# An eight-core state-space mixer: VectorE's decay-gram product behind the four operations on y in even steps

## The chip, the cores and the metric

The program runs on all 8 NeuronCores of one Trainium2 chip. Each core takes 128 of the 1024 tokens (half of one of the four sequences of 256), plus the 128 tokens in front of them. The cores exchange nothing. The time is that of the slowest core, in device microseconds (us), and lower is better. In this text TensorE is PE, VectorE is DVE, ScalarE is ACT, GpSimd is POOL and SyncE is SP, as in the rows of the profile.

## What is computed

A layer norm, then a Mamba-2 mixer with 128 heads of 64 channels in 8 groups, and beside it a feed-forward block whose result gates the mixer:

```python
xn = layernorm(x)
z  = xn @ in_proj_w.T                  # gate, x, B, C, dt
xBC = silu(causal_conv4(xBC) + conv_b)
dt  = softplus(dt + dt_bias); Adt = -exp(A_log) * dt
# within a stretch of tokens i >= j of one head h in group g:
# y[i] = sum_j (C[i].B[j]) * exp(cum[i] - cum[j]) * dt[j] * x[j]  +  D[h] * x[i]
y = y * silu(gate)
y = y * rsqrt(mean(y*y over the group) + 1e-5) * norm_w
s = y @ out_proj_w.T
g = silu(ffn(xn))
out = x + s * g
```

The dot products C.B of a group are its *gram*. The factors exp(cum[i] - cum[j]) of its 16 heads are the *decay*. Their product, head by head, is the matrix that TensorE multiplies with dt * x.

## The kernel before

**Tiling.** The 8192 channels are 16 units of 512 (8 heads each), and two units make a group. Channels of x and B, C are held as channels by tokens while they are convolved, and as tokens by channels from then on. Weights come as items of 128x1024 f32 (512 KB). Each is loaded by SP's queue into one of 7 buffers (`w_raw`), rounded to fp32r by ACT (`w_hi`, L402), and the rest is formed by POOL (`w_lo`, L317, raw minus hi). PE multiplies hi*hi, hi*lo and lo*hi.

**Steps.** A step s works on three units at once: unit a = s is projected (`p_x`, L895) and convolved (L615), unit b = s-1 is gated (`p_g`, L912), transposed and multiplied with its decay matrices (`p_y_prev` L966, `p_y_own` L977), and unit c = s-2 gets its y put together and goes through the output projection (`p_o`, L926). Steps come in pairs, one group per pair. An even step projects B and C of a new group too.

**Order.** Nothing schedules: each engine runs a list of instructions written out by hand, step by step, in one function per engine, and waits on semaphores. So every instruction stands behind the one in front of it on its engine.

**The operation that is moved.** `decayed_gram(u)` (L630) multiplies 8 heads of decay (128x1024) with the gram (`gm`, 128x128, repeated) in place. Both inputs lie in SBUF. It waits for `decay` (ACT's exponentials of the group) and `gram_done`. Its result is read by `from_own(u)` (L977), near the end of PE's step. In odd steps it stands behind `x_dt_prev`; there the group is new. In even steps it is unit b's, the second unit of a group, and its two inputs have been there for most of a step.

**The four operations on y.** `scale_prev` (L652, PSUM times a row), `add_own` (L660), `add_prev` (L667) and `gated` (L673) put y of unit c together, one behind the other. Behind the last, `y_done` releases three things: PE's transposes of y (`y_transposes`, L947, into `p_t`), PE's gate projection of the next unit into `p_g` (it overwrites what `gated` reads), and ACT's squares. Behind the transposes ACT writes `y_hi` (L429), and then DVE writes `y_lo` (L679).

**PE's even step**: project B and C, project x half 0, transposes of y, gate (12 matmuls, 6 for each of two weight items), project x half 1, transposes of x (these wait for ACT's silu and for `y_lo`), output projection, transposes, `from_prev`, feed-forward, `from_own`.

**POOL** runs `w_lo` after `w_lo`, in the order of the items, with one tiny `y_rstd` per pair and the loads of the feed-forward weights (`ffn_w`, L329, issued from POOL's own queue) between them.

Of the kernel before, what the change touches and what calls it, by code (L numbers as in the profile page):

```python
# [95 lines left out]
def block_of(u, p):  # L96

    return BLOCKS * (u // 2) + 1 + 2 * (u % 2) + p
# [8 lines left out]
def build(nc, x_in, w_items, prev_flag, conv_w, conv_b, dt_bias, a_log, d_in, norm_w,  # L107
          gate_t, up_t, down_t, gate_s, up_s, down_s, out):
    with ExitStack() as keep:
# [142 lines left out]
        with nc.Block() as block:  # L252
# [345 lines left out]
            def _(dve):  # L598
# [8 lines left out]
                def conv(m):  # L607

                    dve.wait_ge(tap0, 2 * (m + 1))
                    for s in range(1, TAPS):  # L610
                        for t, (src, dst, col) in enumerate(block_parts(m)):
                            if s > 1:
                                dve.wait_ge(taps, 6 * m + 2 * (s - 2) + t + 1)
                            n = dst.shape[1]
                            dve.scalar_tensor_tensor(dst[:, s:], src[:, 0:n - s], cw[:, col, TAPS - 1 - s:TAPS - s],  # L615
                                                     dst[:, s:], ALU.mult, ALU.add).then_inc(taps, 1)

                def grams(g):
                    dve.wait_ge(gram_mm, g + 1)
                    after(dve, yp_mm, 2 * g)  # L620
                    after(dve, m_done, 2 * g)
                    dve.tensor_copy(gp[:, :], pbc[:, 0:OWN])
                    dve.tensor_tensor(gm[:, :], pbc[:, OWN:2 * OWN], mask[:, :], ALU.mult).then_inc(gram_done, 1)

                def decayed_gram(u):
                    g = u // 2
                    part = lm[g % 2][:, u % 2 * HPU:(u % 2 + 1) * HPU, :]
                    dve.wait_ge(decay, g + 1)
                    dve.wait_ge(gram_done, g + 1)
                    dve.tensor_tensor(part, part, gm[:, :].unsqueeze(1).broadcast_to([P, HPU, OWN]),  # L630
                                      ALU.mult).then_inc(m_done, 1)

                def x_dt_prev(u):
                    dve.wait_ge(xt_mm, 2 * u + 1)
                    after(dve, yp_mm, u)
                    dve.tensor_tensor(by_head(xsp[:, :]), by_head(pt[:, :]), heads(dprev, u), ALU.mult).then_inc(xsp_done, 1)  # L636

                def x_dt_own(u):
                    dve.wait_ge(xt_mm, 2 * u + 2)
                    after(dve, yo_mm, u)  # L640
                    dve.tensor_tensor(by_head(xso[:, :]), by_head(pt[:, :]), heads(dt[:, 1, :], u),
                                      ALU.mult).then_inc(xso_done, 1)

                def skip(u):
                    after(dve, y_sum, u)
                    dve.wait_ge(xt_mm, 2 * u + 2)
                    dve.tensor_tensor(by_head(dx[:, :]), by_head(pt[:, :]), heads(d_row, u), ALU.mult).then_inc(dx_done, 1)

                def scale_prev(u):

                    dve.wait_ge(yp_mm, u + 1)
                    dve.tensor_tensor(by_head(pyp[:, :]), by_head(pyp[:, :]), heads(ecum, u), ALU.mult).then_inc(y_scaled, 1)  # L652

                def add_own(u):

                    dve.wait_ge(yo_mm, u + 1)
                    dve.wait_ge(dx_done, u + 1)
                    after(dve, yt_mm, u - 1)
                    after(dve, sq_done, u - 1)
                    dve.tensor_tensor(y[u % 2][:, :], pyo[:, :], dx[:, :], ALU.add).then_inc(y_sum, 1)  # L660

                def add_prev(u):

                    dst = y[u % 2][:, :]
                    dve.wait_ge(y_scaled, u + 1)
                    dve.wait_ge(y_sum, u + 1)
                    dve.tensor_tensor(dst, pyp[:, :], dst, ALU.add).then_inc(y_whole, 1)  # L667

                def gated(u):
                    dst = y[u % 2][:, :]  # L670
                    dve.wait_ge(y_whole, u + 1)
                    dve.wait_ge(gate_silu, u + 1)
                    dve.tensor_tensor(dst, pg[:, :], dst, ALU.mult).then_inc(y_done, 1)  # L673

                def y_low(u):
                    dve.wait_ge(yh_done, u + 1)
                    for t in range(UT):
                        at = u * UT + t
                        last = dve.scalar_tensor_tensor(yl[:, t, :], pt[:, t * P:(t + 1) * P], nw[:, at:at + 1],  # L679
                                                        yh[:, t, :].bitcast(F32), ALU.mult, ALU.subtract)  # L680
                    last.then_inc(yl_done, 1)
# [123 lines left out]
                for s in range(1, UNITS):  # L805
                    a, b, c = s, s - 1, s - 2
                    if s % 2 == 0:
                        decayed_gram(b)
                        scale_prev(c)
                        add_own(c)  # L810
                        add_prev(c)
                        gated(c)
                        y_low(c)
                        conv(BLOCKS * (a // 2))
                        x_dt_prev(b)
                        conv(block_of(a, 0))
                        x_dt_own(b)
                        conv(block_of(a, 1))
                        skip(b)
                        ffn(s - FFN_FROM)  # L820
                    else:
                        if c >= 0:
                            scale_prev(c)
                            add_own(c)
                            add_prev(c)
                            gated(c)
                        conv(block_of(a, 0))
                        grams(b // 2)
                        if c >= 0:
                            y_low(c)  # L830
                        if c >= 1:
                            y_variance(c // 2)
                        x_dt_prev(b)
                        if s == 1:
                            decayed_gram(0)
                        if s > 1:
                            decayed_gram(b)
                        ffn(s - FFN_FROM)
                        x_dt_own(b)
                        conv(block_of(a, 1))  # L840
                        skip(b)
                        if c >= 1:
                            add_group(c // 2)

                s, b, c = UNITS, UNITS - 1, UNITS - 2
# [319 lines left out]
```

## Time and profile before

| what | value |
|---|---|
| time, median of 3 runs | 357.12 us (356.31 to 357.76) |
| the profiled execution | 357.19 us |
| its slowest core, core 2 | span 355.6 us |
| spans of cores 0 to 7 | 353.7, 347.7, 355.6, 348.5, 344.1, 354.1, 353.8, 351.3 us |
| busy in core 2's span | PE 85%, DVE 72%, ACT 78%, POOL 75% |

The time lies 1.6 us above the span of the slowest core (357.19 - 355.6). Rows are of core 2 unless they say otherwise. A row of the timeline gives the start in us from the span's start, the duration in us, the engine, the line, the operation, what it writes and reads, and in brackets how long the engine had been idle and what ended that. Durations on PE overlap: a matmul of 0.28 us is followed by the next 0.12 us later. In the middle of the span a pair of steps takes 37.8 us; step 12 begins near 251 us.

### The profile page before, as it was taken

What the parts mean: (1) busy time and instruction counts of PE and PEld (TensorE: products, weight loads), DVE (VectorE), ACT (ScalarE), POOL (GpSimd) and SP (SyncE); (2) the same over time, 40 slices, a digit from 0 to 9 for tenths busy, and PEclk for the clock granted to TensorE, in tenths of its full rate; (3) what the DMA queues carried; (4) which work ended last, traced back from release to release, by engine and by line L of the source; (5) the groups of instructions that cost most, each with busy time, mean ns of one, the idle gap of its engine ahead of it and who ended that gap; (6) DMA issues with size and microseconds to landing.
All of it is one profiled execution on the core that took longest, in us unless ns stands there. A gap on an engine that the chain in (4) does not pass through costs nothing.

```text
span 355.6 us, 7654 instructions; the slowest of 8 cores (344.1 to 355.6 us)
## 1 busy us (share of the span) xinstructions
PE 301.8 (85%) x2246; PEld 259.8 (73%) x2246; DVE 257.0 (72%) x517; ACT 276.4 (78%) x508; POOL 265.7 (75%) x133
## 2 busy tenths in 40 slices
PE   0628689799999999999999989998999889986764
PEld 0528678688887978878887868896889778874643
DVE  3423749297948898687959697788778895969663
ACT  0525699998869998897799798889888997975320
POOL 3004509997998969995999699986999599959500
PEclk9985999999999999999999999999999999999697
DMA  4996895699979996879969965976496757740000
GB/s 93 288 106 249 234 329 208 205 233 280 299 232 276 313 305 216 230 223 340 327 180 312 327 243 151 340 236 241 134 322 229 271 175 235 229 129 2 1 1 29
DMA packets 20920, 78.00 MB, mean 219 GB/s; under 512 B 2832, under 2 KB 4368, under 8 KB 19472
## 3 DMA queue, kind: packets, MB, share of 16 engines
q1 hardware_dynamic: 17856, 65.81, 59.6%
q0 software_dynamic: 1728, 11.01, 10.3%
q10 hardware_dynamic: 1296, 0.70, 1.6%
q8 instruction: 19, 0.31, 0.4%
q14 instruction: 21, 0.17, 0.2%
HBM read 77.18 MB, written 0.33 MB: 218 GB/s over the span
## 4 chain that ended last, share of the span: by engine, by line
PE 27%; DMA 21%; issue 16%; ACT 16%; DVE 11%; POOL 6%; SPq 2%; DVEq 1%; ACTq 1%; POOLq 0%
DMA w_raw<-in_w_items 18%; PE p_x L895 11%; ACT w_hi L402 6%; POOL w_lo L317 5%; PE p_o L926 4%; PE p_g L912 4%; DMA ffn_w<-in_up_t 3%; DVE decay L630 3%; ACT L421 3%; ACT decay L444 2%; ACT y_hi L429 2%; PE p_t L947 2%; PE p_bc L1007 2%; PE p_y_own L977 2%; PE p_t L940 1%
## 5 line engine op out<-in xcount | busy, mean ns | idle before, releaser
L317 POOL TENSOR_TENSOR w_lo<-w_raw,w_hi 128x1024 fp32r<-128x1024 f32 x101 | 252.9, 2532 | 65.3 <-ACT w_hi L402 65.1
L402 ACT ACTIVATE w_hi<-w_raw 128x1024 fp32r<-128x1024 f32 (+1 forms) x105 | 107.4, 1055 | 20.0 <-DMA w_raw<-in_w_items 19.8
L615 DVE SCALAR_TENSOR_TENSOR x_conv<-p_x,conv_cols,x_conv 128x255 f32<-128x255 f32 (+2 forms) x192 | 77.6, 474 | 14.3 <-ACT x_conv L413 13.9
L895 PE MATMUL p_x<-xn_hi,w_hi 128*128 128x256 f32 x256 | 74.7, 292 | 2.9 <-DVE x_conv L615 2.9
L895 PE MATMUL p_x<-xn_lo,w_hi 128*128 128x256 f32 x256 | 73.3, 286 | 0.0
L895 PE MATMUL p_x<-xn_hi,w_lo 128*128 128x256 f32 x256 | 73.2, 286 | 0.0
L895 PEld LDWEIGHTS p_x<-xn_hi,w_hi 128*128 128x128 f32 x256 | 50.0, 195 | 4.0 <-issue 3.2
L895 PEld LDWEIGHTS p_x<-xn_lo,w_hi 128*128 128x128 f32 x256 | 50.0, 195 | 0.3
L895 PEld LDWEIGHTS p_x<-xn_hi,w_lo 128*128 128x128 f32 x256 | 49.9, 195 | 0.0
L444 ACT ACTIVATE decay<-decay,cum 128x128 f32<-128x128 f32 x128 | 38.4, 396 | 3.3 <-DMA decay<-cum_rows_dram 3.3
L630 DVE TENSOR_TENSOR decay<-decay,gram_own 128x1024 f32<-128x1024 f32 x16 | 38.6, 2412 | 0.4 <-ACT decay L450 0.4
L679 DVE SCALAR_TENSOR_TENSOR y_lo<-p_t,norm_w_cols,y_hi 128x128 fp32r<-128x128 f32 x64 | 18.0, 344 | 28.4 <-ACT y_hi L429 28.2
L429 ACT ACTIVATE y_hi<-p_t,norm_w_cols 128x128 fp32r<-128x128 f32 x64 | 18.2, 368 | 25.4 <-PE p_t L947 25.4
L413 ACT ACTIVATE x_conv<-p_x,conv_bias,conv_cols 128x256 f32<-128x256 f32 x64 | 32.5, 564 | 5.4 <-PE p_x L895 5.4
L926 PE MATMUL p_o<-w_hi,y_hi 128*128 128x512 f32 x64 | 27.0, 422 | 2.9 <-DVE y_lo L679 2.9
L912 PE MATMUL p_g<-w_hi,xn_hi 128*128 128x512 f32 x64 | 27.2, 426 | 1.7 <-POOL w_lo L317 1.7
L940 PE MATMUL p_t<-ident,x_conv 128*128 128x128 f32 x128 | 19.5, 275 | 7.4 <-DVE x_dt_prev L636 4.2
L926 PE MATMUL p_o<-w_lo,y_hi 128*128 128x512 f32 x64 | 25.8, 402 | 0.0
L912 PE MATMUL p_g<-w_lo,xn_hi 128*128 128x512 f32 x64 | 25.7, 402 | 0.0
L912 PE MATMUL p_g<-w_hi,xn_lo 128*128 128x512 f32 x64 | 25.7, 401 | 0.0
L926 PE MATMUL p_o<-w_hi,y_lo 128*128 128x512 f32 x64 | 25.5, 398 | 0.0
L977 PEld LDWEIGHTS p_y_own<-x_dt_own,decay 128*64 128x64 f32 x512 | 16.5, 138 | 12.1 <-issue 12.1
(125 smaller groups left out, 576.1 us busy)
## 6 DMA issues: line engine op xcount, KB each, us to landing
w_raw<-in_w_items SPq DMA_DIRECT2D x104, 512.0 KB, 7.3
decay<-cum_rows_dram SPq DMA_DIRECT2D x8, 1024.0 KB, 9.9
ffn_w<-in_gate_t POOLq DMA_DIRECT2D x4, 896.0 KB, 13.4
ffn_w<-in_up_t POOLq DMA_DIRECT2D x4, 896.0 KB, 9.7
ffn_w<-in_down_t POOLq DMA_DIRECT2D x3, 1024.0 KB, 9.5
ffn_scale<-in_gate_s SPq DMA_DIRECT2D x4, 224.0 KB, 13.3
ffn_scale<-in_up_s SPq DMA_DIRECT2D x4, 224.0 KB, 10.9
x_tok<-in_x SPq DMA_DIRECT2D x2, 256.0 KB, 3.9
```

The costliest lines, as they stand in the source:

```text
L317: pool.tensor_tensor(wlo[n % NSPLIT][:, cs], raw[n % NRAW][:, cs], whi[n % NSPLIT][:, cs].bitcast(F32), ALU.subtract).then_inc(lo_pool, 1)
L402: act.activation(whi[n % NSPLIT][:, cs], raw[n % NRAW][:, cs], ACT.Copy).then_inc(w_hi_done, 1)
L413: act.activation(dst, src, ACT.Identity, scale=cw[:, col, TAPS - 1:TAPS], bias=cb[:, col:col + 1]).then_inc(tap0, 1)
L429: last = act.activation(yh[:, t, :], pt[:, t * P:(t + 1) * P], ACT.Copy, scale=nw[:, at:at + 1])
L444: last = act.activation(lm[g % 2][:, h, :], lm[g % 2][:, h, :], ACT.Relu, bias=cum[:, at:at + 1], scale=-1.0)
L615: dve.scalar_tensor_tensor(dst[:, s:], src[:, 0:n - s], cw[:, col, TAPS - 1 - s:TAPS - s], dst[:, s:], ALU.mult, ALU.add).then_inc(taps, 1)
L630: dve.tensor_tensor(part, part, gm[:, :].unsqueeze(1).broadcast_to([P, HPU, OWN]), ALU.mult).then_inc(m_done, 1)
L895: last = pe.matmul(bank[:, t * T:t * T + n], w[:, ks], a[:, k, T - n:T], start=k == 0 and m == 0, stop=k == KH - 1 and m == 2)
L912: last = pe.matmul(pg[:, :], a[:, k, own], w[:, ws], start=k == 0 and m == 0, stop=k == KH - 1 and m == 2)
L926: last = pe.matmul(po[:, :], a[:, t, :], w[:, ws], start=u % 2 == 0 and t == 0 and m == 0, stop=u % 2 == 1 and t == UT - 1 and m == 2)
L940: last = pe.transpose(pt[:, t * P:(t + 1) * P], xc[u % 2][:, t, tokens], ident[:, :])
L977: last = pe.matmul(pyo[half, hs], lm[u // 2 % 2][:, u % 2 * HPU + h, half], xso[:, hs], start=True, stop=True)
```

## The change

In even steps DVE's list has `decayed_gram(b)` behind `gated(c)` and no longer in front of `scale_prev(c)`. Nothing is added or taken away; the odd steps and the last two steps stay as they are (step 16 has this order already).

```diff
                 for s in range(1, UNITS):
                     a, b, c = s, s - 1, s - 2
                     if s % 2 == 0:
-                        decayed_gram(b)
                         scale_prev(c)
                         add_own(c)
                         add_prev(c)
                         gated(c)
+                        decayed_gram(b)
                         y_low(c)
                         conv(BLOCKS * (a // 2))
                         x_dt_prev(b)
```

On DVE, at the change from step 11 to step 12, the list of the kernel before reads:

```order
L647 TENSOR_TENSOR d_x<-p_t,d_row 128x512
L704 SCALAR_TENSOR_TENSOR mixer_out<-p_o,y_rstd,mixer_out 128x512
L630 TENSOR_TENSOR decay<-decay,gram_own 128x1024
L652 TENSOR_TENSOR p_y_prev<-p_y_prev,exp_cum 128x512
L660 TENSOR_TENSOR y<-p_y_own,d_x 128x512
L667 TENSOR_TENSOR y<-p_y_prev,y 128x512
L673 TENSOR_TENSOR y<-p_g,y 128x512
L679 SCALAR_TENSOR_TENSOR y_lo<-p_t,norm_w_cols,y_hi 128x128 x4
L615 SCALAR_TENSOR_TENSOR bc_conv<-p_bc,conv_cols,bc_conv 128x255
```

and the changed kernel's, at the same place:

```order
L647 TENSOR_TENSOR d_x<-p_t,d_row 128x512
L704 SCALAR_TENSOR_TENSOR mixer_out<-p_o,y_rstd,mixer_out 128x512
L652 TENSOR_TENSOR p_y_prev<-p_y_prev,exp_cum 128x512
L660 TENSOR_TENSOR y<-p_y_own,d_x 128x512
L667 TENSOR_TENSOR y<-p_y_prev,y 128x512
L673 TENSOR_TENSOR y<-p_g,y 128x512
L630 TENSOR_TENSOR decay<-decay,gram_own 128x1024
L679 SCALAR_TENSOR_TENSOR y_lo<-p_t,norm_w_cols,y_hi 128x128 x4
L615 SCALAR_TENSOR_TENSOR bc_conv<-p_bc,conv_cols,bc_conv 128x255
```

One row, L630, went from in front of the four rows on y to behind them, in each of the steps 2, 4, 6, 8, 10, 12 and 14. On POOL, whose list is the same in both kernels, the steps 11 and 12 read:

```order
L341 TENSOR_TENSOR y_rstd<-y_var_eps,minus_half 128x1
L317 TENSOR_TENSOR w_lo<-w_raw,w_hi 128x1024 x3
L329 DMA ffn_w<-in_down_t 128x2048
L317 TENSOR_TENSOR w_lo<-w_raw,w_hi 128x1024 x10
L341 TENSOR_TENSOR y_rstd<-y_var_eps,minus_half 128x1
```

Nothing moved there; DVE's product, at its old and at its new place, runs beside the three `w_lo` of the second row.

## Rows read from the trace of the kernel before

**Rows 1.** Waits, engine PE: who waited for whom, us in total, times, longest.

```profile
PE p_t L947 <- DVE y L673: 9.7, 8, 4.4
```

**Rows 2.** Timeline of DVE, steps 11 and 12 (start, duration, what).

```profile
243.21 3.36 DVE L630 TENSOR_TENSOR decay<-decay,gram_own 128x1024 f32<-128x1024 f32 x1
...
251.28 1.51 DVE L630 TENSOR_TENSOR decay<-decay,gram_own 128x1024 f32<-128x1024 f32 x1
252.71 0.69 DVE L652 TENSOR_TENSOR p_y_prev<-p_y_prev,exp_cum 128x512 f32<-128x512 f32 x1
...
254.96 0.69 DVE L673 TENSOR_TENSOR y<-p_g,y 128x512 f32<-128x512 f32 x1 [0.17 <-DVE y L667]
257.94 1.13 DVE L679 SCALAR_TENSOR_TENSOR y_lo<-p_t,norm_w_cols,y_hi 128x128 fp32r<-128x128 f32 x4 [2.29 <-ACT y_hi L429]
...
262.76 0.69 DVE L636 TENSOR_TENSOR x_dt_prev<-p_t,dt_prev 128x512 f32<-128x512 f32 x1 [1.74 <-PE p_t L940]
```

**Rows 3.** Timeline of PE, step 12.

```profile
254.71 0.28 PE L895 MATMUL p_x<-xn_lo,w_hi 128*128 128x256 f32 x1
254.83 0.28 PE L895 MATMUL p_x<-xn_hi,w_lo 128*128 128x256 f32 x1
255.91 0.63 PE L947 MATMUL p_t<-ident,y 128*128 128x128 f32 x4 [0.80 <-DVE y L673]
...
257.75 0.39 PE L912 MATMUL p_g<-w_hi,xn_hi 128*128 128x512 f32 x1
```

**Rows 4.** Timeline of PE, the transposes of y in steps 6, 8 and 14.

```profile
141.31 0.63 PE L947 MATMUL p_t<-ident,y 128*128 128x128 f32 x4 [0.84 <-DVE y L673]
...
179.72 0.63 PE L947 MATMUL p_t<-ident,y 128*128 128x128 f32 x4 [0.70 <-DVE y L673]
...
293.71 0.63 PE L947 MATMUL p_t<-ident,y 128*128 128x128 f32 x4 [0.80 <-DVE y L673]
```

**Rows 5.** Timeline of POOL, steps 11 and 12.

```profile
243.09 2.40 POOL L317 TENSOR_TENSOR w_lo<-w_raw,w_hi 128x1024 fp32r<-128x1024 f32 x1 [4.06 <-ACT w_hi L402]
...
251.67 3.39 POOL L317 TENSOR_TENSOR w_lo<-w_raw,w_hi 128x1024 fp32r<-128x1024 f32 x1
...
255.02 2.38 POOL L317 TENSOR_TENSOR w_lo<-w_raw,w_hi 128x1024 fp32r<-128x1024 f32 x1
257.35 0.60 POOL L329 DMA_DIRECT2D ffn_w<-in_down_t  x1
```

**Rows 6.** Timelines of DVE, then of POOL, step 8.

```profile
175.03 1.57 DVE L630 TENSOR_TENSOR decay<-decay,gram_own 128x1024 f32<-128x1024 f32 x1
...
175.48 3.40 POOL L317 TENSOR_TENSOR w_lo<-w_raw,w_hi 128x1024 fp32r<-128x1024 f32 x1
```

**Rows 7.** Timelines of POOL, then of PE, step 2: PE waits for a `w_lo`.

```profile
63.98 2.39 POOL L317 TENSOR_TENSOR w_lo<-w_raw,w_hi 128x1024 fp32r<-128x1024 f32 x1
...
66.52 0.47 PE L912 MATMUL p_g<-w_hi,xn_hi 128*128 128x512 f32 x1 [0.73 <-POOL w_lo L317]
```

**Rows 8.** Timelines of ACT, then of PE, step 4: PE waits for the silu.

```profile
108.79 0.64 ACT L421 ACTIVATE x_conv<-x_conv 128x512 f32<-128x512 f32 x1
...
109.69 0.63 PE L940 MATMUL p_t<-ident,x_conv 128*128 128x128 f32 x4 [0.86 <-ACT x_conv L421]
```

**Rows 9.** Timelines of ACT in step 8, and of PE there.

```profile
175.45 1.06 ACT L402 ACTIVATE w_hi<-w_raw 128x1024 fp32r<-128x1024 f32 x1 [2.00 <-DMA w_raw<-in_w_items]
...
183.37 0.66 ACT L421 ACTIVATE x_conv<-x_conv 128x512 f32<-128x512 f32 x1
...
185.80 0.60 PE L940 MATMUL p_t<-ident,x_conv 128*128 128x128 f32 x4
```

**Rows 10.** Core 7: timeline of PE in step 9, then stretches (last: PEclk, DMA share, GB/s).

```profile
200.65 0.63 PE L940 MATMUL p_t<-ident,x_conv 128*128 128x128 f32 x4 [1.18 <-DVE y_lo L679]
...
200.00:204.00 4.00, 2.78 (x15) 2.40 (x16) 3.32 (x6) 4.00 (x8) 2.78 (x2) 0.80 0.79 326
204.00:207.00 3.00, 3.00 (x11) 2.41 (x10) 3.00 (x7) 3.00 (x5) 3.00 (x2) 0.69 0.50 190
```

## The prediction

> **What bounds the kernel now.** I read the waits of TensorE first, then one even step on three engines side by side: VectorE, TensorE and GpSimd.
>
> In the waits, TensorE's transposes of y wait for VectorE's last operation on y 8 times, 9.7 us in total, the longest 4.4 us [rows 1]. The longest belongs to step 16, which keeps its order; the rest are near 0.8 us each, one in nearly every even step.
>
> In step 12 VectorE runs the decay product at 251.28 and then the four operations on y; the last starts at 254.96 and ends at 255.65 [rows 2]. TensorE's last matmul of the projection starts at 254.83. Matmuls of this kind follow each other at 0.12 us (254.71, 254.83), so the next could start at 254.95. It starts at 255.91 [rows 3]. So TensorE loses 0.96 us, which the row shows as 0.80 idle, because the matmul's modelled end reaches 0.16 us past the next start. I use this below: loss = idle + 0.16.
>
> From 255.91 on TensorE has no further wait in that step, and the next y transposes (step 13) follow their projection directly. So what TensorE gains there is passed on, unless something else is late.
>
> **The product at its old place.** It costs the chain of y 1.43 us: the first y operation starts at 252.71 and would start at 251.28. Everything on y moves that much: the last one ends at 254.22. From there to the transposes the row of before has 0.26 us (255.65 to 255.91), so they could start at 254.48, half a microsecond before TensorE is ready (254.95). The end of the projection is the next limit, and the gain of a step is 0.96, not 1.43.
>
> **What else could be late: GpSimd.** The gate projection behind the transposes takes its weights in two halves. The second half starts at 257.75 [rows 3] and needs a `w_lo` that ends at 257.40 (255.02 + 2.38) [rows 5]. In step 2, where TensorE did wait for one, it started at 66.52 behind an end at 66.37 (63.98 + 2.39), a hand-off of 0.15 [rows 7]. So before the change only 0.20 us is to spare here (257.75 - 257.40 - 0.15). If this `w_lo` did not move, the gain of a step would be 0.20 us and no more.
>
> It moves, because of where the decay product runs. Beside it, one `w_lo` takes 3.39 instead of 2.40 us [rows 5]: the two engines take turns. In the odd step `w_lo` starts at 243.09 and the product 0.12 later; the product ends at 246.57, 1.08 after that `w_lo` (245.49), and takes 3.36 us [rows 2, 5]. At its old place in step 12 it waits only for the rest of a `w_lo`, 0.4 us, takes 1.51, and the `w_lo` at 251.67 pays 1.0 us. This is the one ahead of the critical one.
>
> At the new place the product starts at 254.14 (0.08 before the last y operation ends, as the row at 252.71 against 251.28 + 1.51). The `w_lo` from 251.67, not stretched any more, lets the next start at 254.03 (2.36 later). So GpSimd is there first by 0.11 us, nearly the margin of the odd step (0.12), where GpSimd went first. Then:
> - The critical `w_lo` ends at 254.03 + 2.38 = 256.41, TensorE may use it at 256.56, and wants it at 257.75 - 0.96 = 256.79. It holds, by 0.23 us.
> - The product waits for it and ends at 256.41 + 1.08 = 257.49, after 3.35 us. VectorE pays 1.84 us more than before, beside other work: `y_lo` could not start before `y_hi` anyway. It starts at about 257.4, where before it was 257.94 after 2.29 us of idling, and `x_dt_prev`, due at 261.80, still has over 1 us of idle time in front of it (before: 1.74) [rows 2]. Cost nothing; without that cover it would be 1.84 us a step.
> - The 1.0 us that GpSimd pays falls on the `w_lo` behind the load of `ffn_w`, partly beneath that load's issue (0.60 us), and the load is issued about 1 us earlier, in step with TensorE. Nothing lost.
>
> The Trainium skill, SBUF — State Buffer, § Who interferes with whom, says that a VectorE instruction with two SBUF inputs and a GpSimd instruction that reads SBUF exclude each other, and that whoever issues first keeps the pair for its whole instruction. The 3.36 us of the odd step agree. By this rule a lead of any size suffices, and the steps 6 and 8 below go like step 12; it also speaks against this change, since the moved product now pays a whole `w_lo`.
>
> **The sum, step by step, on core 2.**
> - Step 2: 0. TensorE waits for `w_lo` right behind [rows 7].
> - Step 4: 0. TensorE has another wait of 0.86 us in the same step, for a silu of ScalarE, which does not hang on y [rows 8].
> - Step 6: 0.84 + 0.16 = 1.00 [rows 4].
> - Step 8: 0.70 + 0.16 = 0.86 [rows 4], less what ScalarE holds back. Its silu ends at 184.03, behind a wait of 2.00 us for a transfer [rows 9]. With 1.00 and 0.86 gained TensorE would come at 185.80 - 1.86 = 183.94; with the hand-off of 0.26 (109.69 against 109.43 in step 4 [rows 8]) the silu allows 184.29 if the transfer is no earlier. That takes 0.35: 0.51 is left.
> - Steps 10, 12 and 14: three of 0.96 [rows 3, 4] = 2.88. No transfer is waited for there.
>
> Together 4.39 us. In the steps 6 and 8 GpSimd's lead is smaller: in step 8 the product would start at 175.03 + 2.86 = 177.89, the critical `w_lo` at 175.48 + 2.36 = 177.84 [rows 6], 0.05 us ahead. No row has so small a lead. The bounds are the two orders: 1.00 and 0.51 if GpSimd is first, 0.20 each if VectorE is. I take GpSimd first, as 0.05 is nearer to the 0.12 at which it won than to any row in which it lost.
>
> The profiled execution took 357.19 us, so the forecast is 357.19 - 4.39 = 352.80. The median shown is 357.12, which is the same. The other slow cores (354.1, 353.8, 353.7) gain a similar sum, so core 2 stays the slowest.
>
> **The rivals.**
> - **The early steps give little.** VectorE is first in the steps 6 and 8 (0.20 each), or transfers, for which ScalarE already waits 2.00 us [rows 9], do not come sooner. Gain 2.88 + 0.40 = 3.28: 353.9. For it: the lead of 0.05. Against: nothing firm.
> - **VectorE is first everywhere.** The product then runs inside the critical `w_lo`, which ends at 257.40 as before, and each of five steps gains 0.20: 356.2. The wait on y is replaced by one on `w_lo`. For it: 0.11 us is a thin lead, and a start in the trace need not be the moment at which the memory is claimed. Against: the odd step, with the same lead.
> - **More than the sum.** Weight buffers come free earlier, the transfers follow, step 4 gives its 1.00 and step 8 its 0.35: 351.4.
> - **Slower.** The faster pace asks for the same bytes sooner. Where a weight comes late enough for TensorE to idle over 1 us, the granted clock falls. Core 7 shows it once: after 1.18 us of idling it was 0.80 and 0.69 in the next 4 and 3 us [rows 10], which loses 0.20 x 4 + 0.31 x 3 = 1.7 us, with 0.9 more for the idling itself (1.18 against the 0.3 usual there). At 2.6 us each, two such places eat the gain; with three on the slowest core the time is 352.8 + 7.8 = 360.6. Against it: core 2, the one with the latest transfers, shows no such place in the middle now.
>
> **How the numbers follow.** Forecast 352.8: 0.44 (by itself 352.3 to 353.4). Early steps give little, 353.9: 0.25. VectorE first everywhere, 356.2: 0.17. More than the sum, 351.4: 0.08. Slower, 360.6: 0.06. A measurement of this kernel can tell about 0.5% (1.8 us) from no change. So faster 0.44 + 0.25 + 0.08 = 0.77, same 0.17, slower 0.06. The range is 351.2 to 356.2: it holds the first two and the fourth case, and half of the third, whose centre is its upper end.
>
> **What would show each step.**
> - The idle time before the y transposes in the steps 4 to 14 is gone, and a y operation starts where the product did.
> - The product in even steps takes about 3.35 us. If it takes about 1.2 instead, VectorE was first; then the gate's second half waits for `w_lo` by some tenths.
> - The `w_lo` in front of the critical one takes 2.4 us, no longer 3.4.
> - A pair of steps takes 36.8 us from step 10 on (before 37.8).
> - `y_lo` starts with little or no idle time, `x_dt_prev` still idles.
>
> The prediction is wrong if TensorE finds a new wait of the same size in each even step, or if the transfers set the pace of the whole first half.

## The result, and the profile after

| | kernel before | changed kernel |
|---|---|---|
| median | 357.44 us (4 runs) | 352.13 us (4 runs: 351.21 to 355.24) |
| ratio to before | | 0.987 [0.9826, 0.9913] |
| the profiled execution | 357.19 us, core 2 slowest | 355.24 us, core 6 slowest |
| median span of the eight cores | 352.5 us | 347.1 us |

The change takes 5.3 us off the median (357.44 - 352.13). One of the four executions before the change (369.4 us) fell into a slower state, which some executions of any kernel on all eight cores show; without it the median before is 357.12 us and the gain 5.0 us, and all ratios here leave such executions out. The interval of the ratio stands for 3.1 to 6.2 us. The profiled execution of the changed kernel is the slowest of its four.

The waits of TensorE on its slowest core (who waited for whom, us in total, times, longest):

```profile
PE p_t L940 <- ACT x_conv L421: 6.1, 8, 2.4
...
PE p_t L947 <- DVE y L673: 4.9, 2, 4.4
...
PE p_g L912 <- POOL w_lo L317: 2.0, 2, 1.7
```

The wait on y stood at 9.7 us in 8 places [rows 1]. Two are left, 4.4 us in step 16 and 0.4 behind it; the six in the steps 4 to 14 are gone. The first row is new at the top.

VectorE's timeline of the changed kernel, core 6, step 12 (start, duration, what):

```profile
249.86 0.68 DVE L652 TENSOR_TENSOR p_y_prev<-p_y_prev,exp_cum 128x512 f32<-128x512 f32 x1
...
252.09 0.69 DVE L673 TENSOR_TENSOR y<-p_g,y 128x512 f32<-128x512 f32 x1 [0.17 <-DVE y L667]
252.70 3.37 DVE L630 TENSOR_TENSOR decay<-decay,gram_own 128x1024 f32<-128x1024 f32 x1
255.99 1.11 DVE L679 SCALAR_TENSOR_TENSOR y_lo<-p_t,norm_w_cols,y_hi 128x128 fp32r<-128x128 f32 x4
...
260.34 0.69 DVE L636 TENSOR_TENSOR x_dt_prev<-p_t,dt_prev 128x512 f32<-128x512 f32 x1 [1.29 <-PE p_t L940]
```

The product takes 3.37 us instead of 1.51 [rows 2]. `y_lo` starts 0.08 before the product's modelled end, without the 2.29 us of idling that it had, and `x_dt_prev` still idles 1.29 us: the longer product is covered.

TensorE's timeline in the same step:

```profile
253.39 0.29 PE L895 MATMUL p_x<-xn_hi,w_lo 128*128 128x256 f32 x1
253.52 0.60 PE L947 MATMUL p_t<-ident,y 128*128 128x128 f32 x4
```

The transposes of y follow the last matmul of the projection after 0.13 us, where they came 0.80 idle later [rows 3]. They start at 216.71 in step 10, 253.52 in step 12 and 290.33 in step 14: 36.8 us a pair, before 37.8.

GpSimd's timeline there:

```profile
250.24 2.40 POOL L317 TENSOR_TENSOR w_lo<-w_raw,w_hi 128x1024 fp32r<-128x1024 f32 x1
252.61 2.38 POOL L317 TENSOR_TENSOR w_lo<-w_raw,w_hi 128x1024 fp32r<-128x1024 f32 x1
254.94 0.60 POOL L329 DMA_DIRECT2D ffn_w<-in_down_t  x1
255.56 2.79 POOL L317 TENSOR_TENSOR w_lo<-w_raw,w_hi 128x1024 fp32r<-128x1024 f32 x1
```

The first row, the `w_lo` ahead of the critical one, takes 2.40 us and no longer 3.39 [rows 5]. The second row, the critical one, starts 0.09 us before the product comes and keeps its 2.38. The product gets its turn at the issue of the load; the `w_lo` behind it pays 0.4 us.

**What core 6 lost.** A row of ScalarE in step 4 of the same core:

```profile
100.55 1.06 ACT L402 ACTIVATE w_hi<-w_raw 128x1024 fp32r<-128x1024 f32 x1 [5.11 <-DMA w_raw<-in_w_items]
```

and TensorE behind it, with the same place of step 8:

```profile
109.35 0.63 PE L940 MATMUL p_t<-ident,x_conv 128*128 128x128 f32 x4 [2.42 <-ACT x_conv L421]
...
186.09 0.63 PE L940 MATMUL p_t<-ident,x_conv 128*128 128x128 f32 x4 [1.79 <-ACT x_conv L421]
```

then stretches of step 4, and one of step 8 (the first columns are the engines' busy times; PEclk stands third from the end):

```profile
101.00:109.00 8.00, 5.93 (x39) 5.20 (x37) 3.46 (x6) 8.00 (x26) 7.43 (x5) 1.00 0.90 292
109.00:113.00 4.00, 3.65 (x13) 2.98 (x14) 4.00 (x12) 4.00 (x8) 1.90 (x1) 0.68 1.02 280
113.00:116.00 3.00, 3.00 (x14) 2.16 (x13) 1.90 (x6) 3.00 (x4) 3.00 (x3) 0.86 0.99 253
...
186.00:190.00 4.00, 3.92 (x21) 3.36 (x22) 4.00 (x12) 4.00 (x7) 2.16 (x1) 1.00 0.96 308
```

A weight comes late, ScalarE rounds it late, its silu is late, and TensorE idles 2.42 us (before, on this core: 0.81). In the 7 us behind that the granted clock is 0.68 and 0.86, a mixture of its two levels (1.0 is 2.4 GHz, 0.5 is 1.2). From the y transposes of step 4 to those of step 5 core 6 took 20.5 us before and 23.5 after. An estimate of its parts gives 1.6 of idling (2.42 - 0.81) and 1.7 of clock (0.32 x 4 + 0.14 x 3), 3.3 together. Core 3 shows the same place with 3.14 us of idling and 5.9 us lost. This is the mechanism that the prediction had priced as "Slower", at one place on each of two cores. Its condition, idling of over 1 us, does not hold as a rule: the clock stayed at 1.00 behind 1.79 us in step 8 of core 6 (last row), and behind 1.26 us in step 8 of core 7 and 1.15 us in step 4 of core 2. From the transposes of step 4 to those of step 14 the cores 0 to 7 gained 5.2, 4.1, 5.7, -1.1, 4.4, 4.7, 1.5 and 3.8 us. So the small gain of this one execution (357.19 to 355.24) is no measure of the change; the medians are.

### The profile page after: what moved, and what is told of

Read it like the earlier page. It is cut to its first block, busy times and chain, and to the rows that moved or that the text cites. A ratio compares the mean times of both kernels' runs of the same rounds, so it can differ in the third digit from the quotient of the medians.

```text
span 353.7 us, 7654 instructions; the slowest of 8 cores (342.8 to 353.7 us)
## 1 busy us (share of the span) xinstructions
PE 303.8 (86%) x2246; PEld 262.7 (74%) x2246; DVE 268.9 (76%) x517; ACT 275.4 (78%) x508; POOL 262.3 (74%) x133
## 4 chain that ended last, share of the span: by engine, by line
PE 31%; ACT 20%; DMA 18%; issue 13%; DVE 7%; POOL 6%; SPq 2%; ACTq 1%; DVEq 0%; POOLq 0%
DMA w_raw<-in_w_items 16%; PE p_x L895 12%; ACT w_hi L402 6%; POOL w_lo L317 6%; PE p_o L926 5%; ACT decay L444 4%; PE p_g L912 4%; PE p_bc L895 2%; PE p_y_own L977 2%; DMA decay<-cum_rows_dram 2%; ACT L421 2%; ACT x_conv L413 2%; ACT y_hi L429 2%; PE p_bc L1007 2%; PE p_t L940 2%
## 5 line engine op out<-in xcount | busy, mean ns | idle before, releaser
L317 POOL TENSOR_TENSOR w_lo<-w_raw,w_hi 128x1024 fp32r<-128x1024 f32 x101 | 249.4, 2498 | 65.4 <-ACT w_hi L402 65.2
L402 ACT ACTIVATE w_hi<-w_raw 128x1024 fp32r<-128x1024 f32 (+1 forms) x105 | 106.7, 1051 | 20.5 <-DMA w_raw<-in_w_items 20.5
L630 DVE TENSOR_TENSOR decay<-decay,gram_own 128x1024 f32<-128x1024 f32 x16 | 51.3, 3206 | 0.4 <-ACT decay L450 0.4
L926 PE MATMUL p_o<-w_hi,y_hi 128*128 128x512 f32 x64 | 28.3, 441 | 2.9 <-DVE y_lo L679 2.9
L940 PEld LDWEIGHTS p_t<-ident,x_conv 128*128 128x128 f32 x128 | 14.6, 141 | 16.3 <-issue 14.7
L926 PE MATMUL p_o<-w_lo,y_hi 128*128 128x512 f32 x64 | 26.7, 417 | 0.0
L926 PE MATMUL p_o<-w_hi,y_lo 128*128 128x512 f32 x64 | 26.5, 414 | 0.0
```

Of the source, the lines that this page charges most:

```text
L317: pool.tensor_tensor(wlo[n % NSPLIT][:, cs], raw[n % NRAW][:, cs], whi[n % NSPLIT][:, cs].bitcast(F32), ALU.subtract).then_inc(lo_pool, 1)
L402: act.activation(whi[n % NSPLIT][:, cs], raw[n % NRAW][:, cs], ACT.Copy).then_inc(w_hi_done, 1)
L926: last = pe.matmul(po[:, :], a[:, t, :], w[:, ws], start=u % 2 == 0 and t == 0 and m == 0, stop=u % 2 == 1 and t == UT - 1 and m == 2)
L940: last = pe.transpose(pt[:, t * P:(t + 1) * P], xc[u % 2][:, t, tokens], ident[:, :])
```

## The experiments

Ratios are to the kernel before, run on the same chip beside it; the changed kernel's own is 0.987, and 0.9847 [0.9783, 0.9911] where it was run a second time (beside the order held by a wait, below). Changed lines are shown against the changed kernel unless the text says otherwise.

### Only the three late steps

```diff
                     if s % 2 == 0:
-                        decayed_gram(b)
+                        if s < 10:
+                            decayed_gram(b)
...
                         gated(c)
+                        if s >= 10:
+                            decayed_gram(b)
```

(against the kernel before)

> The decay product stands behind the y operations in the steps 10, 12 and 14 alone; in the steps 2 to 8 it stands in front, as in the kernel before. Theory A (each even step gives what TensorE waited for y, 0.96 us, and the steps 10 to 14 give it in full since no transfer is late there): 2.9 us faster than before, about 354.4 us where before is 357.3, and 2 us slower than the changed kernel. Rival B (the early steps, where the whole chip waits for transfers, bring most of the gain): under 1.5 us faster than before.

354.56 us, ratio 0.9914 [0.9883, 0.9946]: 3.1 us of 357.94 (1.9 to 4.2 by the interval). The three steps give what the sum had for them (2.88). On all cores the y transposes of an even step follow those of the step before after 18.4 us in the steps 4 to 8, and 17.4 from step 10 on. The rest of the changed kernel's gain, some 2 us, would be that of the early steps; the times alone don't show it, as this interval overlaps the changed kernel's.

### A short pause of GpSimd in front of the critical w_lo

```diff
-                        for n in ahead[2:5]:
+                        for n in ahead[2:4]:
+                            low(n)
+                        pool.memset(tick[:, 0:1], 0.0)
+                        for n in ahead[4:5]:
                             low(n)
```

> The changed kernel with one more GpSimd instruction in each odd step, a memset of one column (some tenths of a us), between the second and the third of the three w_lo that run beside VectorE's product. It reads nothing, so VectorE, which comes 0.1 us behind the point where the third w_lo started, should now be first. Theory A (the gain of an even step hangs on GpSimd being first, so that the w_lo of the gate's second half ends 1 us earlier): the product takes about 1.2 us instead of 3.4, this w_lo takes 3.4 and ends about 1.1 us later, TensorE waits for it inside the gate in every even step, and 0.8 to 1.2 us a step are lost: 4 to 6 us slower than the changed kernel, about the time of before. Rival B (the order at the memory does not matter, only y does): slower by no more than 7 times the memset, under 1 us in all.

352.82 us, ratio 0.9841 [0.9781, 0.9902]: no different from the changed kernel. It didn't make the case that it was meant for. GpSimd's timeline, core 4, step 12:

```profile
248.81 0.09 POOL L382 MEMSET tick<- 128x1 f32 x1
248.87 2.39 POOL L318 TENSOR_TENSOR w_lo<-w_raw,w_hi 128x1024 fp32r<-128x1024 f32 x1
```

The product came at 248.94. The memset moved `w_lo` by some 0.04 us only (the next operation starts before the modelled end of the last), and GpSimd was first by 0.07 all the same. As a test it says nothing but that 0.07 is enough. In step 4 of core 4, where the product came before the critical `w_lo` (99.64 against 100.73), this `w_lo` took 3.32 us and TensorE idled 1.05 for it.

### A longer pause

The same edit with `tick[:, :]`, 256 columns.

> The changed kernel with a memset of 256 columns on GpSimd between the second and the third of the three w_lo. The memset of one column took 0.09 us and put the third w_lo off by only 0.04 us, so that it still started 0.07 us ahead of the product in the steps 6 to 14; in step 4, where the product was first, TensorE waited 1.05 us for the w_lo. The longer memset should put the third w_lo off by 0.2 us or more, behind the product, in all steps from 6 on. Theory A (the gain hangs on GpSimd being first): the product takes about 1.2 us in the steps 6 to 14, the third w_lo takes 3.3, TensorE waits 1.0 to 1.2 us for it in the gate, a pair of steps takes 37.8 us again and the time is 4 to 6 us above the changed kernel's, near that of before. Rival B (only y matters): a pair takes 36.8 to 37.0 us, under 1.5 us above the changed kernel's.

356.87 us, ratio 0.9985 [0.9951, 1.002]: the whole gain is gone. Core 7, step 12, the timelines of VectorE, GpSimd and TensorE in this order:

```profile
251.96 1.22 DVE L634 TENSOR_TENSOR decay<-decay,gram_own 128x1024 f32<-128x1024 f32 x1
...
251.84 0.30 POOL L382 MEMSET tick<- 128x256 f32 x1
252.11 3.31 POOL L318 TENSOR_TENSOR w_lo<-w_raw,w_hi 128x1024 fp32r<-128x1024 f32 x1
...
255.57 0.47 PE L916 MATMUL p_g<-w_hi,xn_hi 128*128 128x512 f32 x1 [0.80 <-POOL w_lo L318]
```

Now the product is first by 0.15 us. It takes 1.22 us, the critical `w_lo` 3.31 instead of 2.38, and on this core TensorE waits 0.80 us for it in every even step from 6 to 14 (1.06 in step 4), where it had waited 0.80 for y. Pairs take 37.9 us. A quarter of a microsecond on GpSimd decides over four to five on the chip: the gain hangs on who comes first, and this is the prediction's rival "VectorE is first everywhere" made to happen (356.2 was its price). The wait is smaller than the 1.0 to 1.2 us expected.

### The product made tiny

```diff
+                    if u % 2 and u < UNITS - 1:
+                        dve.tensor_tensor(part[:, 0, 0:1], part[:, 0, 0:1], gm[:, 0:1], ALU.mult).then_inc(m_done, 1)
+                        return
```

> The changed kernel with the product of the even steps cut to one column (left out: nearly all of the decay-gram product of the second unit of each group, so the output is not the reference's). VectorE is free 3.3 us earlier in each even step and GpSimd never waits there. Theory A (at its new place the product is wholly hidden): within 0.5 us of the changed kernel. Rival B (its 3.35 us at the new place still hold something up, y_lo or GpSimd's later w_lo): 2 to 5 us faster than the changed kernel.

351.27 us, ratio 0.9823 [0.9776, 0.987], with most of the even steps' product left out; its interval overlaps that of the changed kernel. In the middle its pairs take 36.8 us too. So in these steps the product at its new place costs the path nothing. VectorE's groups by line in this kernel (count, then busy us, mean ns, then idle before):

```profile
L631 DVE TENSOR_TENSOR decay<-decay,gram_own 128x1 f32<-128x1 f32 x7 | 16.0, 2288 | 0.0
```

A product of one column still takes 2.29 us: nearly all of it is waiting for the turn.

### The product one place further back

```diff
                         gated(c)
-                        decayed_gram(b)
                         y_low(c)
+                        decayed_gram(b)
```

> In even steps the product stands one place further back, behind y_lo. It then starts when y_lo is done, about 1 us later than it did, and runs beside the w_lo behind the load of ffn_w. Theory A (y_lo is not what TensorE waits for in even steps, and x_dt_prev has over 1 us of idle time in front of it): y_lo starts 0.3 to 1.7 us earlier, TensorE nothing, within 0.7 us of the changed kernel; if the product's wait of up to 2.4 us now reaches past x_dt_prev's start, up to 1 us a step slower on VectorE alone and still hidden. Rival B (y_lo behind the product is on the path): 2 us or more faster.

438.32 us, ratio 1.23 [1.221, 1.239]: some 80 us slower, and a clear miss. VectorE's timeline, core 2, step 12:

```profile
294.56 1.13 DVE L679 SCALAR_TENSOR_TENSOR y_lo<-p_t,norm_w_cols,y_hi 128x128 fp32r<-128x128 f32 x4 [2.72 <-ACT y_hi L429]
295.60 16.43 DVE L630 TENSOR_TENSOR decay<-decay,gram_own 128x1024 f32<-128x1024 f32 x1
```

GpSimd's, the row of `w_lo` together and its first alone, and TensorE's behind it:

```profile
294.63 16.31 POOL L317 TENSOR_TENSOR w_lo<-w_raw,w_hi 128x1024 fp32r<-128x1024 f32 x7
294.63 2.42 POOL L317 TENSOR_TENSOR w_lo<-w_raw,w_hi 128x1024 fp32r<-128x1024 f32 x1
...
314.73 1.09 PE L940 MATMUL p_t<-ident,x_conv 128*128 128x128 f32 x4 [12.72 <-DVE x_dt_prev L636]
```

The product comes 0.97 us into a `w_lo` and gets no turn at the end of it, nor of the six behind it. It ends at 312.03, 1.09 us after GpSimd has run dry (310.94). None of the seven is stretched (16.31 us together, 2.33 each). All that stands behind it on VectorE waits, and TensorE with it, 12.7 us. In the steps 2 and 4 of this core the load's issue stood directly behind the `w_lo` into which the product came, and it got in there, after 2.4 and 2.7 us. In step 8 another `w_lo` stood between, and the issue behind that one did not help:

```profile
192.49 17.05 DVE L630 TENSOR_TENSOR decay<-decay,gram_own 128x1024 f32<-128x1024 f32 x1
...
191.55 4.75 POOL L317 TENSOR_TENSOR w_lo<-w_raw,w_hi 128x1024 fp32r<-128x1024 f32 x2
196.25 0.57 POOL L329 DMA_DIRECT2D ffn_w<-in_down_t  x1
196.85 11.60 POOL L317 TENSOR_TENSOR w_lo<-w_raw,w_hi 128x1024 fp32r<-128x1024 f32 x5
```

So "the two engines take turns", on which the prediction's working rested, is no rule.

### What decides it: three variants

Each changes one thing in the kernel of the last experiment. On VectorE, a filler between `y_lo` and the product:

```diff
                         y_low(c)
+                        dve.memset(tick[:, 0:16], 0.0)
                         decayed_gram(b)
```

> The order of the kernel whose product stands behind y_lo (438 us, its product waited through up to seven w_lo, 16.4 us), with a small memset on VectorE between y_lo and the product. Theory C (the waiting comes from what VectorE ran just before the product, the four y_lo operations with their scalar column): the product takes 3.5 us or less and the time is below 360 us. Rival D (it comes from GpSimd's side, which keeps the memory through a row of w_lo): the product again takes over 14 us in the steps 6 to 14 and the time is near 438 us.

442.97 us (one execution); the product took 16.37 us (core 2, step 10, at 254.06). So it is not `y_lo` standing directly in front of it.

On GpSimd, a pause between the two `w_lo` behind the load:

```diff
-                        for n in ahead[5:7]:
+                        for n in ahead[5:6]:
+                            low(n)
+                        pool.memset(tick[:, 0:1], 0.0)
+                        for n in ahead[6:7]:
                             low(n)
```

> The same order, with a memset of one column on GpSimd between the two w_lo behind the load of ffn_w, so that the w_lo beside which the product comes is followed by an instruction that reads no memory. Theory D1 (the product gets its turn at a GpSimd instruction that does not read): it gets in at the memset and takes under 3 us, and the time is below 360 us. Rival D2 (a product that comes while a row of w_lo is running waits until GpSimd runs dry): over 14 us in the steps 6 to 14, near 438 us.

439.74 us (two executions). VectorE's and GpSimd's timelines, core 2, step 10:

```profile
256.46 16.43 DVE L634 TENSOR_TENSOR decay<-decay,gram_own 128x1024 f32<-128x1024 f32 x1
...
255.46 2.40 POOL L318 TENSOR_TENSOR w_lo<-w_raw,w_hi 128x1024 fp32r<-128x1024 f32 x1
257.81 0.10 POOL L385 MEMSET tick<- 128x1 f32 x1
257.86 13.94 POOL L318 TENSOR_TENSOR w_lo<-w_raw,w_hi 128x1024 fp32r<-128x1024 f32 x6
```

The waiting product lets a memset of 0.10 us pass and doesn't get in.

On GpSimd, the load in front of the three `w_lo`, so that none stands just ahead of the `w_lo` into which the product comes:

```diff
-                        for n in ahead[2:5]:
-                            low(n)
                         ffn_loads(s)
-                        for n in ahead[5:7]:
+                        for n in ahead[2:7]:
                             low(n)
```

> The order with the product behind y_lo (438 us), with GpSimd's load of ffn_w in odd steps ahead of the three w_lo instead of behind them. The product then comes in the midst of a row of w_lo that is four or more long, not in the first one behind a load. Theory E (the product loses its turn because a load was issued just ahead of the w_lo beside which it comes): it takes its turn after one w_lo, under 3.6 us, and the time is below 362 us. Rival D2 (whatever the load, a product that comes more than about 0.5 us into a w_lo of an unbroken row waits until GpSimd runs dry): over 12 us in the even steps from 6 on, and 430 us or more.

437.56 us (one execution), the product 16.42 us (core 2, step 12, at 305.89, within a row of ten `w_lo`). The load ahead isn't it either. Two rows of VectorE and three of GpSimd, core 4, steps 4 and 12, show how little the outcome follows the place:

```profile
103.70 15.58 DVE L628 TENSOR_TENSOR decay<-decay,gram_own 128x1024 f32<-128x1024 f32 x1
310.40 7.17 DVE L628 TENSOR_TENSOR decay<-decay,gram_own 128x1024 f32<-128x1024 f32 x1
...
103.64 2.39 POOL L317 TENSOR_TENSOR w_lo<-w_raw,w_hi 128x1024 fp32r<-128x1024 f32 x1
105.98 0.57 POOL L329 DMA_DIRECT2D ffn_w<-in_gate_t  x1
...
316.45 3.34 POOL L317 TENSOR_TENSOR w_lo<-w_raw,w_hi 128x1024 fp32r<-128x1024 f32 x1
```

At 103.70 the product comes 0.06 us into a `w_lo` with a load's issue behind it, which is the very situation of the changed kernel, and still waits 15.58 us. At 310.40 it comes 1.02 us into one, as in the other cores, and gets in after 7.17 us, before GpSimd runs dry; the next `w_lo` is stretched. In the steps 6 to 14 of these four kernels the product mostly came 0.9 to 1.1 us into a `w_lo` and lost; in the changed kernel it came within 0.13 us of the start of the critical one in all 48 cases of the steps 4 to 14, and got in at the load each time. That is a pattern, not a cause, and the other traces speak against the moment of arrival. In the kernel of the next experiment the product of the steps 4 to 14 came 1.3 to 1.4 us into a `w_lo` in 41 of 48 cases, with nothing but more `w_lo` directly behind; it got its turn at the end of the first in 40, and waited for two in one (VectorE's timeline there, core 0, step 12):

```profile
242.99 4.48 DVE L630 TENSOR_TENSOR decay<-decay,gram_own 128x1024 f32<-128x1024 f32 x1
```

Before the change it came 1.9 to 2.0 us into a `w_lo` in these steps and always got in at its end; in the four kernels here it also lost where it came 1.5 to 2.2 us into one (nine cases, all but two in step 4). What decides stays open. Not tried was the order behind the product: in the four kernels the convolution stands directly behind it.

### The odd product first

```diff
                         if c >= 0:
                             y_low(c)
-                        if c >= 1:
-                            y_variance(c // 2)
                         x_dt_prev(b)
...
                             decayed_gram(b)
+                        if c >= 1:
+                            y_variance(c // 2)
```

> The changed kernel with the two small operations on the variance, in odd steps, behind x_dt_prev and the decay product instead of in front of them. They wait 1.4 us for ScalarE's squares, and x_dt_prev and the odd product stand behind that wait. Theory A (in odd steps TensorE's waits of 0.74 us for x_dt_prev and 0.43 us for x_dt_own come from this wait and from the product's 2.4 us behind a w_lo): x_dt_prev starts about 0.2 us earlier, the odd product about 0.2 us ahead of the w_lo instead of 0.12 us behind it and takes 1.2 us instead of 3.4, and TensorE gains 0.5 to 0.9 us in each odd step from 9 on, 2 to 3.5 us in all, if VectorE's earlier even product does not then get in front of the critical w_lo. Rival B (it does: the even product comes over 2 us earlier and stretches that w_lo): the gain is given back in each even step, within 1 us of the changed kernel or slower.

355.39 us, ratio 0.9938 [0.991, 0.9965]: slower than the changed kernel by some 2 us (the intervals touch at their ends), as the rival had it. VectorE's, GpSimd's and TensorE's timelines, core 7:

```profile
241.58 1.22 DVE L630 TENSOR_TENSOR decay<-decay,gram_own 128x1024 f32<-128x1024 f32 x1
...
251.64 2.13 DVE L630 TENSOR_TENSOR decay<-decay,gram_own 128x1024 f32<-128x1024 f32 x1
...
252.65 3.35 POOL L317 TENSOR_TENSOR w_lo<-w_raw,w_hi 128x1024 fp32r<-128x1024 f32 x1
...
256.15 0.47 PE L912 MATMUL p_g<-w_hi,xn_hi 128*128 128x512 f32 x1 [1.35 <-POOL w_lo L317]
```

The odd product goes first and takes 1.22 us instead of 3.36. That moves all of VectorE forward, so the even product comes 1.0 us before the critical `w_lo` instead of 0.1 behind its start, stretches it, and TensorE waits 1.35 us. An engine made faster lost the race that it should lose.

### The order held by a wait

```diff
                         gated(c)
+                        dve.wait_ge(lo_pool, lo_count(AT["g", b, 0]))
                         decayed_gram(b)
+                        if c >= 2:
+                            add_group((c - 1) // 2)
                         y_low(c)
```

with the odd step of the last experiment, the addition of a finished group (`add_group`, L704) taken out of the odd steps to the place shown, in step 16 too, and `y_rstd` on GpSimd behind the third `w_lo`. It was run beside the changed kernel on one chip:

> The changed kernel itself once more, on the same chip as the next two, for a closer figure. Forecast and first result: 4 to 6 us (1.1 to 1.7%) faster than before.

> A version meant to beat both, built on what the runs so far showed. Odd steps: x_dt_prev and the product ahead of the variance, so that the odd product is ahead of the first w_lo (1.2 us instead of 3.4). Even steps: the product waits for the second of the three w_lo, so that the third, which the gate needs, is always ahead of it. On GpSimd y_rstd moves behind the third w_lo, which ends 0.56 us earlier, and the group's sum on VectorE moves from the end of the odd step to behind the even product. Theory A (what is left in a pair is TensorE's 0.74 and 0.43 us in the odd step, and the third w_lo decides whether a gain there is kept): TensorE keeps 0.5 to 0.6 us a pair from step 9 on, 1.5 to 2.5 us faster than the changed kernel. Rival B (GpSimd and the transfers set the pace by now): within 1 us of it.

The changed kernel: 353.95 us, ratio 0.9847 [0.9783, 0.9911]. This one: 350.76 us, ratio 0.9785 [0.9737, 0.9833]. The intervals overlap. Its trace shows where it gains and loses: from the y transposes of step 15 to those of step 16 it takes 14.2 us instead of 17.0, since `add_group` no longer stands in front of the chain of y there (the wait of 4.43 us is 2.00). But its pairs take 37.0 to 37.1 us from step 10 on, up to 0.3 more. The product now ran beside `y_rstd`, which took 1.57 us instead of 0.56, and TensorE waited 0.53 us for a `w_lo` in the output projection of an even step.

### The same with y_rstd back at its place

> The version that was best so far, with GpSimd's small operation y_rstd put back where the changed kernel has it, between the second and the third w_lo of an odd step (the part that had moved it behind the third w_lo is undone). In the best version so far the product of VectorE then ran beside y_rstd, which took 1.55 instead of 0.56 us, every later w_lo came 1 us later, and TensorE waited 0.53 us for one of them in the output projection of each even step from 10 on; its pairs of steps took 37.1 to 37.2 us against 36.8 for the changed kernel, and its gain came from step 16 (14.2 us instead of 17.0 from the y transposes before it). Theory A (the order of arrival at the shared memory decides who is stretched, and the product gets its turn at the load's issue when it comes within 0.5 us of the third w_lo's start): the product runs beside the issue of the load as in the changed kernel, 0.4 us is paid by the w_lo behind it, the wait of 0.53 us is gone, pairs take 36.4 to 36.8 us, step 16 keeps its 14.2, and the time is 1 to 2 us below the best so far: a ratio to the kernel before of 0.973 to 0.976, about 348.5 to 349.5 us. Rival F (what made the pairs longer is not y_rstd but the odd step, where w_lo now pays 1.06 us for the product that goes first): the wait of 0.53 us stays or moves by some tenths only, pairs take 37.1 us, and the ratio is 0.978 as before. Rival G: the product comes too late into the w_lo and waits through the row behind it; then the time is over 400 us.

348.9 us, ratio 0.9758 [0.9714, 0.9802], before 357.55: 8.7 us below the kernel before, the fastest that was run, though its interval overlaps that of the last one. On core 6 its y transposes stand at 216.0, 252.7 and 289.5 us (pairs of 36.7 and 36.8), and at 309.5 and 323.7 around step 16 (14.2). VectorE's timeline of core 6, step 12, then GpSimd's, then TensorE's:

```profile
249.50 0.69 DVE L673 TENSOR_TENSOR y<-p_g,y 128x512 f32<-128x512 f32 x1 [0.17 <-DVE y L667]
252.81 3.20 DVE L630 TENSOR_TENSOR decay<-decay,gram_own 128x1024 f32<-128x1024 f32 x1 [2.62 <-POOL w_lo L317]
...
254.87 0.60 POOL L329 DMA_DIRECT2D ffn_w<-in_down_t  x1
255.49 2.79 POOL L317 TENSOR_TENSOR w_lo<-w_raw,w_hi 128x1024 fp32r<-128x1024 f32 x1
...
255.07 0.47 PE L914 MATMUL p_g<-w_hi,xn_hi 128*128 128x512 f32 x1 [0.36 <-POOL w_lo L317]
```

VectorE is ready for the product 2.6 us early, as it was in the experiment of the odd product, and the wait keeps it behind the start of the critical `w_lo` (252.54). In all 48 cases of the steps 4 to 14 the product came 0.27 to 0.65 us behind that start. The wait of 0.53 us is gone; one of 0.36 for the critical `w_lo` has come.

Against the changed kernel the pairs gain next to nothing; the 2.8 us of step 16 are most of the difference. And the wait holds the even steps only. In the odd ones, from step 3 on, the product took 1.2 us in 45 of 56 cases and 2.9 to 3.4 in the others (VectorE's timeline, core 5, step 13, where a pair took 37.9 us):

```profile
270.13 3.42 DVE L630 TENSOR_TENSOR decay<-decay,gram_own 128x1024 f32<-128x1024 f32 x1
```

## Why the prediction came out as it did

352.8 us was forecast and 352.13 measured: inside the range, and 0.2 us below the narrow range of the likeliest case (352.3 to 353.4). Not all of its working held.

- **The wait on y.** Right: gone in the steps 4 to 14, with the projection's end as the next limit. A step gains 1.0 us (36.8 a pair instead of 37.8), the sum had 0.96. The late steps alone gave 3.1 us for 2.88.
- **GpSimd is first by 0.11 us.** Right: 0.09 measured, and from 0.00 to 0.06 in the steps 4 to 8, where 0.05 was worked out and nothing so small had been seen. That it won even there was a guess that came off. In all 48 cases (steps 4 to 14, eight cores) the critical `w_lo` took 2.4 us. That this is the condition of the gain was shown by the longer pause: with the order turned the ratio is 0.9985.
- **The product at its new place.** 3.35 us forecast, 3.37 measured, and hidden: with a product of one column the pairs are no shorter. The 0.4 us on the `w_lo` behind the load and `y_lo` without idling are as worked out.
- **The rule of turns.** Wrong as a rule. It held at the new place and not one place further on. The prediction took it from two positions and would have given the same price to the position that costs some 80 us. At the new place the product got in at the load in all 48 cases, but no row the prediction used could have told the two places apart.
- **The sum on core 2.** This is the step that failed. "The other slow cores gain a similar sum, so core 2 stays the slowest" didn't hold. Step 4 was put at 0 and gave 1.0 us at its y transposes, on every core; on core 2 the silu wait behind them only rose from 0.86 to 1.15 us. From there to step 14 core 2 gained 5.7 us where the sum had 4.39. Of the difference 0.8 came between the transposes of the steps 6 and 7, where the sum had nothing. Part of it is a wait for a feed-forward weight in step 6, gone after the change (TensorE's timeline of the kernel before):

```profile
152.64 0.44 PE L995 MATMUL p_bc<-ffn_w,xn_hi 128*128 128x448 f32 x1 [0.58 <-DMA ffn_w<-in_up_t]
```

At this place the other cores changed by anything from a gain of 0.5 us to a loss of 0.7, so that belongs to the transfers of one execution and not to the change. Core 6 gained 1.5 and core 3 lost 1.1, by late transfers and the clock behind them. Terms too small on one core and a cost on other cores that the sum left out nearly cancel in the median; that the number came so close is in part luck. The early steps seem to have given some 2 us (5.0 in all, 3.1 from the late ones), where the sum had 1.51.
- **The clock behind an idle TensorE.** Wrong as a condition: idling of 1.15, 1.26 and 1.79 us left it at 1.00, that of 2.42 and 3.14 us was followed by 0.5. The kernel before already showed 1.38 us with no fall (core 5, step 2).
- **Step 2.** 0 forecast, and near it: on core 2 TensorE waits there for `w_lo` 0.53 and 1.68 us, before 1.01 and 0.73, which is 0.5 us more behind a wait on y of 0.15 us that is gone.

The Trainium skill (SBUF — State Buffer, § Who interferes with whom) has the pair exclude each other for a whole instruction, whoever issues first. The pauses agree as to the first comer: ahead by 0.07 us GpSimd kept 2.39 us, behind by 0.15 its `w_lo` took 3.31. A product that waits through seven of GpSimd's instructions, as in the order behind `y_lo`, waits for more than the one whole instruction of whoever was first; there the measurement decides.

## What to carry to other kernels

Where VectorE and GpSimd both work on SBUF, look for the one instruction on which TensorE waits and make sure that it is first by a wait in the program, since tenths of a microsecond on either engine turn the order and with it the whole gain. Do it for each such place: the last kernel does it in the even steps alone. Read the duration of the other, hidden operation at its new place at once: one place further on it was 16.4 us instead of 3.4. When a program runs on several cores, work out the sum for each of those that finish late, with the transfers that each waits for.

## What the runs showed of the hardware

- A VectorE product with both inputs in SBUF can wait through seven `w_lo` of GpSimd: 16.4 us for 1.2 us of work, with not one of the seven stretched. A memset of 0.10 us and a load's issue of 0.57 went by without letting it in. Elsewhere the same product got in at the end of the first `w_lo`, whether it came 0.1, 1.3 or 2.0 us into it. What decides is open.
- The loser pays the whole of the other's operation: `w_lo` 3.3 to 3.5 us instead of 2.4 beside a product that took 1.2, `y_rstd` on one column 1.57 instead of 0.56, the product on one column 2.29.
- A memset of one column on GpSimd takes 0.09 us but moves what stands behind it by some 0.04 us; one of 256 columns takes 0.30.
- After 2.42 and 3.14 us of idling TensorE had a clock of 0.68 and 0.50 over the next 4 us, and was back at 1.0 within 7 us behind the idling. After 1.15, 1.26 and 1.79 us in the same execution it stayed at 1.0; in the kernel before, one idling of 1.18 us on core 7 was followed by 0.80 [rows 10].
